# Graph layers on one core: more places for x2, hp, probT and out_sb, own PSUM banks for the last two graphs' attention, halved scores, normed rows on VectorE, and a re-ordered program

### Which function is being tuned?

```python
h = relu(layernorm(x))
for i in range(3):                       # gated graph layer
    m = h @ weight[i]
    aggr = einsum('bst,bsd->btd', A, m)
    h = gru_cell(aggr, h, w_ih, w_hh, b_ih, b_hh)
x = x + h
h = relu(layernorm(x)) @ W.T             # graph attention layer
e = leaky_relu(h@a1 [i] + h@a2 [j], 0.2)
att = softmax(where(adj > 0, e, -9e15), axis=2)
x = x + att @ h
```

### Which lines change?

Places: x2 gets 3 places (index i % 3 in place of k % 2), hp 4 (index k), probT 4 (one per chunk), out_sb 2, the second in the space of the weights `inner_in` that are no longer needed. The store semaphore becomes two.

The iteration 17 (`last_step`) projects into X and HN, and the last graph's attention (iteration 19, `gru_done(i - 1)`) takes its neighbour terms into HN, turns its probabilities into R and Z in turn, and attends into IN; its four probT copies are made by DVE. The last graph's scores and offsets are split in two halves. In iterations 17 and 18 the normed rows are made by DVE in one step per chunk, and POOL's x2c and h2n fall away there.

Order: the call lists of all engines are written anew, also that of `full`. The fillers are now 11 before the second step of graph 0 and 5 at the end. The core of the diff:

```diff
             def centre2(i, k):
-                if on(i, GA):
+                if on(i, GA) and not last_step(i) and not gru_done(i):
...
-            centre2(17, 1)
             scale2(17, 1)
-            normed2(17, 1)
             scale2(18, 2)
-            centre2(18, 2)
-            normed2(18, 2)
...
+            def normed2(i, k):
+
+                if last_step(i) or gru_done(i):
+                    dve.wait_ge(mv2_done, (i - (GA - 1)) * C)
+                    dve.wait_ge(rstd2_done, i - (GA - 1))
+                    for c in range(C):
+                        nd = dve.tensor_scalar(h2n[:, c], x2[:, i % 3, c], mv2[:, c, 0:1], rstd2[:, c:c + 1], ALU.subtract, ALU.mult)
+                    nd.then_inc(h2n_done, 1)
...
+            def scores(i, k, lo=0, hi=C):
...
+                    for c in range(lo, hi):
+                        dve.tensor_tensor_reduce(out=g[:, k % 2, c], in0=(HN if gru_done(i - 1) else G0)[:], in1=neg_ring[:, k, c], scale=1.0,
...
+            def turned_prob(i, k, c):
+
+                if gru_done(i - 1):
+                    dve.wait_ge(prob_turned, (i - GB) * C + (c + 1))
+                    dve.tensor_copy(probT[:, c], (R, Z)[c % 2][:]).then_inc(last_probT_done, 1)
...
             def project(i, k):
                 if on(i, GA):
-                    if on(i, GB) and not gru_done(i):
+                    if last_step(i):
+                        pe.wait_ge(agg_lo_done, through(i, 2))
+                        pe.wait_ge(hnb_done, through(i, 2))
+                    elif on(i, GB) and not gru_done(i):
...
-                    three_own, last_own = (X, IN) if gru_done(i) else (G1, G2)
+                    three_own, last_own = (X, IN) if gru_done(i) else (X, HN) if last_step(i) else (G1, G2)
...
-            idle(18, 0, 14)
-            turn_normed(18, 2)
-            idle(18, 0, 5)
+            attend(17, 1, 0)
+            turn_result(18, 2)
+            turn_prob(17, 1, 1)
+            attend(17, 1, 1)
+            turn_prob(17, 1, 2)
+            attend(17, 1, 2)
+            turn_prob(17, 1, 3)
+            turn_prob(18, 2, 0)
+            turn_normed(18, 2)
+            attend(17, 1, 3)
             project(18, 2)
-            idle(18, 0, 3)
+            turn_prob(18, 2, 1)
             neighbour_terms(19, 3)
-            idle(18, 0, 2)
```

More of the change, by code:

```diff
@@ L141, in graph_block @@
         rsum = sb("rsum", [P, 2, C])
-        probT = sb("probT", [P, 2, C, P])
-        out_sb = sb("out_sb", [P, C, D])
+        probT = sb("probT", [P, C, C, P])
+        out_sb = [sb("out_sb", [P, C, D]), inner_in[:, 0:C * D].rearrange("p (c d) -> p c d", c=C)]
         X, R, Z, HN, IN = (bank(n) for n in ("X", "R", "Z", "HN", "IN"))
         G0, G1, G2 = (bank(n) for n in ("G0", "G1", "G2"))
-        inner_loaded, outer_loaded, stored = sem("inner_loaded"), sem("outer_loaded"), sem("stored")
+        inner_loaded, outer_loaded = sem("inner_loaded"), sem("outer_loaded")
+        stored = [sem(f"stored{j}") for j in range(2)]
         x_loaded = [sem(f"x_loaded{j}") for j in range(2)]
@@ L213, in store @@
                 sp.wait_ge(out_done, (j + 1) * C)
-                sp.dma_start(out[j], out_sb[:]).then_inc(stored, 16)
+                sp.dma_start(out[j], out_sb[j % 2][:]).then_inc(stored[j % 2], 16)
             load_x(0, 0)
@@ L224, in _ @@
                     store(i - (GB + 1))
-            sp.wait_ge(stored, 16 * (B + 1))
+            for j in range(2):
+                sp.wait_ge(stored[j], B // 2 * 16)
         @block.gpsimd
@@ L446, in turned_prob @@
             def turned_prob(i, k, c):
-                if on(i, GB):
+                if on(i, GB) and not gru_done(i - 1):
                     act.wait_ge(prob_turned, (i - GB) * C + (c + 1))
-                    act.copy(probT[:, c % 2], G1[:]).then_inc(probT_done, 1)
+                    act.copy(probT[:, c], G1[:]).then_inc(probT_done, 1)
             def full(i):
+                natural_high(i - 1, (i - 1) % RING, 2)
+                update_gate(i - 1, (i - 1) % RING, 0)
+                values(i - 1, (i - 1) % RING)
@@ L846, in offsets @@
+                    dve.scalar_tensor_tensor(out=nb2[:, k % 2, lo:hi], in0=fi, scalar=SLOPE, in1=ltop[:, lo:hi], op0=ALU.mult,
                                              op1=ALU.subtract).then_inc(nb_done, 1)
@@ L1108, in _ @@
             new_state(16, 0, 1)
-            scores(17, 1)
-            offsets(17, 1)
+            scores(17, 1, 0, 4)
+            offsets(17, 1, 0, 4)
             natural_low(16, 0, 2)
```

552 lines of the change are left out of this document (276 added, 276 removed).

### What does the profiler show before the change?

The page is one execution under the profiler, slowest core; times in us unless marked ns, Lnnn a source line. Parts: engine busy times, 40 slices in busy tenths (PEclk is TensorE's granted clock), DMA queues, the critical chain, the costliest instruction groups (busy, mean ns, idle before and its releaser), DMA issues.

```text
span 472.5 us, 8260 instructions
## 1 busy us (share of the span) xinstructions
PE 456.6 (97%) x2644; PEld 386.0 (82%) x2644; DVE 426.0 (90%) x1085; ACT 355.2 (75%) x640; POOL 142.2 (30%) x169
## 2 busy tenths in 40 slices
PE   8799999999999999999999999999999999998986
PEld 7577787788888888888888888888888888887875
DVE  4878998999999999999999999999999999988863
ACT  3457667778978797887879787897879788677484
POOL 3222444232423224232422323242322423133300
PEclk9989999999999999999999999999999999999999
DMA  8400020300203030210203020020302000000001
GB/s 332 175 1 0 2 111 1 112 3 27 109 22 112 24 111 12 45 80 24 111 24 112 24 76 37 28 107 24 111 24 113 9 15 2 22 2 22 24 2 45
DMA packets 7243, 26.43 MB, mean 56 GB/s; under 512 B 800, under 2 KB 800, under 8 KB 5152
## 3 DMA queue, kind: packets, MB, share of 16 engines
q1 hardware_dynamic: 7200, 25.90, 15.1%
HBM read 21.70 MB, written 4.19 MB: 55 GB/s over the span
## 4 chain that ended last, share of the span: by engine, by line
PE 85%; DVE 7%; ACT 5%; issue 2%; POOL 1%; DMA 1%; DVEq 0%; SPq 0%
PE X L1187 18%; PE G L1303 11%; PE G L1292 5%; PE R L1171 5%; PE R L1173 4%; PE Z L1173 4%; PE Z L1171 4%; PE R L1172 4%; PE Z L1172 4%; PE X L1237 3%; PE G L1270 3%; PE IN L1173 2%; PE IN L1171 2%; PE HN L1171 2%; PE IN L1172 2%; PE HN L1173 2%
## 5 line engine op out<-in xcount | busy, mean ns | idle before, releaser
L1187 PE MATMUL X<-A_ring,nat_hi 128*128 128x512 f32 x192 | 79.0, 411 | 1.0 <-DVE nat_lo L747 1.0
L1187 PE MATMUL X<-A_ring,nat_lo 128*128 128x512 f32 x192 | 76.0, 396 | 0.0
L1303 PE MATMUL G<-hp,probT 128*128 128x128 f32 x512 | 65.3, 275 | 0.7 <-DVE out_sb L864 0.7
L1303 PEld LDWEIGHTS G<-hp,probT 128*128 128x128 f32 x512 | 62.2, 192 | 2.1 <-issue 0.9
L852 DVE SCALAR_TENSOR_TENSOR prob<-e 128x512 f32<-128x512 f32 x64 | 48.2, 753 | 9.3 <-ACT e L444 8.0
L382 ACT CAST agg_hi<-X 128x512 fp32r<-128x512 f32 x48 | 28.1, 586 | 34.5 <-PE X L1187 34.4
L262 POOL TENSOR_TENSOR hT_lo<-hT,hT_hi 128x512 fp32r<-128x512 f32 x19 | 24.5, 1290 | 92.0 <-ACT hT_hi L370 72.2
L402 ACT ACTIVATE tr<-R,bias 128x512 f32<-128x512 f32 x48 | 33.4, 695 | 24.6 <-PE R L1173 24.6
L443 ACT ACTIVATE e<-g,nb 128x512 f32<-128x512 f32 x64 | 46.3, 724 | 6.7 <-DVE nb L845 6.7
L444 ACT ACTIVATE e<-g,nb 128x512 f32<-128x512 f32 x64 | 45.7, 714 | 0.0
L1187 PEld LDWEIGHTS X<-A_ring,nat_hi 128*128 128x128 f32 x192 | 36.5, 190 | 11.1 <-DVE nat_lo L747 3.0
(11 more groups left out here) (127 smaller groups left out, 1210.8 us busy)
## 6 DMA issues: line engine op xcount, KB each, us to landing
adj_raw<-in_adj SPq DMA_DIRECT2D x16, 1024.0 KB, 5.1
x_ring<-in_x SPq DMA_DIRECT2D x16, 256.0 KB, 2.7
out_x<-out_sb SPq DMA_DIRECT2D x16, 256.0 KB, 2.0
inner_in<-in_inner SPq DMA_DIRECT2D x1, 384.0 KB, 6.0
outer_in<-in_outer SPq DMA_DIRECT2D x1, 325.0 KB, 5.5
```

The lines of the kernel that those rows point to most:

```text
L1187: mm = pe.matmul(X[:], part[s][:, c], A_ring[:, (k - s) % RING, c], start=(c == 0 and part is nat_hi), stop=(c == C - 1 and part is nat_lo))
L1303: mm = pe.matmul(G2[:, c * D:(c + 1) * D], probT[:, c % 2, j], hp[:, (k + 1) % 2, j, 0:D], start=(j == 0), stop=(j == C - 1))
```

### What were the times without the change?

| | |
|---|---|
| runs | 474.7, 474.96, 475.09 us; median 474.96 |
| profiled execution | 474.28 us, its span 472.5 us |
| PE, DVE, ACT, POOL busy | 97%, 90%, 75%, 30% of the span |
| chain that ended last | PE 85%, DVE 7%, ACT 5% |
| mean granted PE clock | 0.995 |

### What did the forecast say?

PE was taken as the bound, saturated in the full iterations, so gains lay at both ends: A 3.4, B (full iterations) -0.3, C 4.7, together 7.8 off 474.28, 466.5; against the median 467.2, put at 467.0, range 463.0 to 472.5.

### Faster or slower?

New time over old: 0.9838, so faster.

The changed kernel takes **466.92 us** (median of 4 runs, 466.79 to 468.56) against 475.02 for the kernel before on the same chip (4 runs, 474.70 to 475.14): ratio 0.9838, interval 0.9816 to 0.9861. The forecast was 467.0 us, 463.0 to 472.5. The profiled execution took 466.79 with a span of 464.9; the one before took 474.28 with a span of 472.5. So the traces differ by 7.5 to 7.6 us, the medians by 8.1; the sum of the prediction was 7.8 on the trace. The 468.56 is one of the four runs of the changed kernel, with a mean granted clock of 0.995 where the other three have 0.999 to 1.000; it was not traced.

The account below looks back on a forecast made before the run.

Parts of the forecast that it names:

- Low clock at the start: Start, 23.27 to 27.48 us: fillers in PE's wait restore the full clock for eleven matmuls; gain 1.7 us.
- The stall at 88.69: Graph entry: PE's wait for nat_lo goes once the cast precedes the scores and a triple precedes the neighbour matmuls; gain 1.0.
- A: The start, first 108 us where graphs enter: fuller clock, moved weight product, removed stall and small gaps; gain 3.4 us.
- Full iterations: Eleven full iterations and neighbours: PE's work stays 27.0 us each, a tight DVE loop may add a little; loss 0.3 us.
- To the last new state: End: two transposes and one product fewer, one transpose more, ahead of the last update gate's triple; gain 1.3 us.
- From it to the turned rows: End, last state to turned rows: scores replace the output, normed rows made on DVE in 0.9; loss 0.3 us.
- To the last graph's first score: End, from the turned rows: fillers and waits for copies and probabilities go, scores start 3.9 us later; gain 2.2.
- From it to the last output: End, from the last graph's first score: halved scores, copies on DVE, 12.7 us instead of 14.5; gain 1.8.
- C: The end of the kernel: four pieces giving 5.0 us, less 0.3 for overlapping last stores; gain 4.7 us.
- Rival 1: End bound by another queue, such as ACT copies behind exponentials, halving the last two pieces' gain; +3 to 470, chance 0.10.
- Rival 2: Clock falls at the end because 25 of 30 fillers go; 3 to 4.5 us more, 471, chance 0.07.
- Rival 3: nat_lo stall recurs each iteration as hT_lo slips; 1.0 to 1.1 us eleven times, 479; chance 0.05, small form 0.05.

Follow-up runs that it names:

- b_fill: The kernel before with only the 11 filler calls of the start added ahead of the state turned by the first weight; 473.00 us, ratio 0.9971.
- a_no_fill: The changed kernel without its 11 filler calls at the start; 468.19 us, ratio 0.9873 to the kernel before.
- a_act_copies: The changed kernel with the last graph's four turned-probability copies given back to ACT; 467.70 us, ratio 0.9862 to the kernel before.
- a_residual_first: The changed kernel with the last graph's residual and statistics ahead of its scores, its turned result ahead of the previous graph's attention; 468.03 us.
- b_cast: The kernel before with only DVE's cast hT_hi moved ahead of the scores in iteration 4; 473.28 us, ratio 0.9979.
- b_places: The kernel before with only the added places (x2, hp, probT, out_sb) and their semaphores, order untouched; 474.81 us, ratio 1.0013.
- a_pool_rows: The changed kernel with the normed rows of iterations 17 and 18 made on POOL again; 468.74 us, ratio 0.9882 to the kernel before.
- a_whole_scores: The changed kernel with the last graph's scores and offsets whole again, not halved; 467.99 us, ratio 0.9866 to the kernel before.

### Why was the prediction right?

- **Low clock at the start, 1.7.** The mechanism was right, the size somewhat large: 1.34 and 1.65 at the second step in the traces of b_fill and a_no_fill, 1.2 and 1.3 by their medians. I had read 4.21 us against 2.53 for eleven matmuls; waits that appear behind faster ones (DVE's agg_lo, 0.25 in b_fill) take some of it back. **Third weight product into the wait, 0.3**: with the re-ordered triples it makes the rest of the lead of 1.89, 0.2 to 0.6; it was not tried by itself. Together 2.0 forecast, 1.9 measured.
- **The stall at 88.69, 1.0.** Right: 0.96 with the cast alone moved, 0.97 in its trace, for the reason given. The **other small gaps, 0.4**: the lead grew by 3.26 - 1.89 = 1.37 up to 104.19, which leaves 0.4 beside the stall. Sum of A: 3.4 forecast, 3.26 measured.
- **Full iterations, -0.3.** The sign was wrong: +0.6. Ten iterations take 269.16 (project at 104.19 and 373.35) against 270.00 before (107.45 and 377.45): 0.08 less each, not 0.03 more. The lead fell by 0.27 in the next and stood at 3.83. DVE and ACT delivered in time, as laid out. That PE needs less than 27.0 for the same instructions I had excluded; where the 0.08 lies was not tried and stays open. One thing did change: before, one probability in ten of the eleven full iterations took 0.99 or 1.00 beside POOL's x2c (123.89 and 150.89 are the first two), in the changed kernel none takes more than 0.69 there, and x2c takes 1.40 instead of 1.04. PE shows no wait on either, so this need not be it.
- **To the last new state, 1.3.** The step that failed: it gave 0.6. The operations counted were right, but the count took every DVE row at its undisturbed length. One probability took 1.57 beside POOL's h2n, and in the new order it starts too late for PE's product to cover it. Without that overlap the piece gives 0.6 + 0.6 = 1.2.
- **From it to the turned rows, -0.3**: -0.5. The four rows on DVE took 1.12, the upper bound and not the 0.9 chosen: with two scalars per partition they cost what the four steps of the output do.
- **To the last graph's first score, 2.2**: 2.14. **From it to the last output, 1.8**: 1.83. This agreement is not earned by the terms as they are written. They add up to 12.1 us, not to the 12.7 that the prediction states (1.8 + 5.5 + 0.7 + 0.7 + 0.9 + 1.2 + 1.3), so by its own terms the gain would have been 2.4. Measured are 12.69 (449.41 to 462.10): 2.00 instead of 1.8 to the first exponential, 5.59 instead of 5.5 for the four pairs, and 5.10 instead of 4.8 for the rest, where the last turn starts at 458.27, behind a product, and not when its probability is done. In the 3.9 of the piece ahead of it the terms make 3.65; it measured 3.93. The copy from PSUM on DVE took 0.69 (taken 0.7); the instruction behind it starts 0.6 after it. The Trainium skill had it so (VectorE: DVE Perf Modes, section "Why PSUM operands drop a tier": no double rate for fp32 from PSUM), and the trace agrees: 0.69 against the cast's 0.43. **The stores, a cost of 0.3** (5.0 - 0.3 = 4.7): right. The span shrank by 7.6 and the last output by 7.9. The two are issued 1.25 apart (460.87, 462.12).
- **Sum.** 7.8 forecast, 7.6 measured in the span. C gave 7.90 - 3.83 = 4.07 less 0.3 for the stores, 3.8 in place of 4.7; B gave 0.6 in place of -0.3. The two misses of 0.9 cancel, and that is luck: the mechanisms were right for A and three pieces of C, the total was better than its parts. The low end of the range takes 4.7 for A and 6.5 for C; the bounds named for A add up to 4.2, and no terms are given that make 6.5.
- **Rival 1** (another queue bounds the end) did not happen: the two pieces that it would have halved gave 3.97 of the 4.0. ACT still waits 2.6 us around 440 (0.90 and 1.69) and has no idle time left from the last graph's first exponential to its last; a_act_copies shows what four more copies there cost. **Rival 2** did not happen in the trace, but the margin is narrow: the five fillers that were kept decide 1.5 us, and in two of six executions of a_residual_first, whose end differs in a few lines, the time was 1.7 us longer, in the one traced by a low clock from 447 to 451 us. That the 468.56 of the changed kernel is the same is likely by its clock of 0.995 but was not traced. Why the change could do without the other 25 was argued, not tried: before, without any, 3.13 us stand empty, and in the changed kernel no wait behind 420 us is longer than 0.88. From 435 on PE does little but transposes and 128-column products, is busy 3.54 of 5 us in 440:445, and the clock stays at 1.00. The rule that the prediction cites from the Trainium skill (TensorE: Matmul & The Clock Gate, section "Part 4: PE-mode transpose") did no harm in this trace; no run separates the transposes from the products between them, so it stays open. **Rival 3** did not happen: hT_lo ends before ltop (109.89 + 1.30 and 111.77 in the first full iteration), and ltop takes 0.16 or 0.17 in every iteration.

### What carries over to other kernels?

When instructions are re-ordered, ask of each short one what POOL does at that moment: a POOL instruction with two SBUF operands that starts just ahead of such a DVE one more than doubled the DVE one here, and either another order or an added wait gives it back. It costs time only where PE has too little work in front of what waits. Before filler matmuls are taken out, look for the waits of PE that they cover, and measure: waits of 1.34 and 3.13 us brought the clock down, one of 1.55 did not, and one kernel lost it in some executions and not in others. So look at more than one execution. Where the last tile's chain is bare, halving its first DVE step, so that the next engine starts on the first half, is cheap and gave 1.1 to 1.3 us here. And add up the terms of a sum once more before it goes out: here one was 0.6 off and agreed with the result by it.

### What did the runs show of the hardware beyond what was expected?

- When DVE and POOL both read two operands from SBUF, the one that starts second ended only after the first in every pair looked at here: prob takes 0.69 alone and 1.57 beside h2n, 1.53 beside x2c, and ends 0.54 and 0.55 after them; ltop on 4 columns takes 0.16 alone and 1.27 beside hT_lo, with which it ends. DVE's scores, with one operand from PSUM, keep 0.69 beside hT_lo (in the changed kernel at 82.74, hT_lo from 82.30 to 83.59). POOL pays where DVE started first: x2c takes 1.40 against 1.04 (a_pool_rows at 430.36, DVE's probability ahead of it from 430.19), and h2n, which started first at 415.81, keeps its 1.04. The Trainium skill names it in GPSIMD Engine Reference, section "1. Specifications" (interfaces to SBUF shared with VectorE, contention with DVE instructions of two SBUF inputs); the traces agree and give the price.
- The granted clock fell to 0.67 in a window of 5 us around a wait of only 1.34 us, behind 128-column products and transposes; five fillers in that wait kept it at 1.00. In a_residual_first it was 0.50 to 0.54 from 447 to 450 us behind waits of 0.84 and less, and in a_whole_scores 1.00 behind one of 1.55.
- A low clock at the start goes with a spread of the times: the 29 runs of the kernel before beside b_fill lie between 473.15 and 476.0, while b_fill, with the clock full there, has ten of twelve within 472.83 to 473.18. The three traces of the old order without fillers have 0.87, 0.68 and 0.65 in 20:25 (before, b_cast, b_places), with mean clocks of 0.995, 0.993 and 0.991. That the start is the cause in the untraced runs is not shown.
